# Three input loads moved beside the first bucket, and 50 scatters moved from a projection to a dense net

## The edit

The second edge list (two arrays of 128 KB) and the node features (3125 KB) are no longer loaded in the first stage. SyncE loads them in the block of the first bucket, ahead of the store that blanks the table. The third cut of the 256 scatters moves from 165 to 115: "head2" has 30 instead of 80, "net2" 141 instead of 91.

```diff
-def bucket(nc, c, kit, name, key_i, other_i, weight, table, places, deg=None, side=()):
+def bucket(nc, c, kit, name, key_i, other_i, weight, table, places, deg=None, side=(), loads=()):
...
-        weighs, lows, lowused, degs = (s.sem(n) for n in ("weighs", "lows", "lowused", "degs"))
+        weighs, lows, lowused, degs, fetched = (s.sem(n) for n in ("weighs", "lows", "lowused", "degs", "fetched"))
...
                 @block.sync
                 def _(sp):
+                    for to, given in loads:
+                        sp.dma_start(to, given).then_inc(fetched, 16)
                     sp.wait_ge(blank, 3)
                     sp.dma_start(table.by_lane(), table.rec[:]).then_inc(blanked, 16)
                     sp.wait_ge(blanked, 16)
+                    if loads:
+                        sp.wait_ge(fetched, 16 * len(loads))
...
-DST3_AT = (50, 85, 165)
+DST3_AT = (50, 85, 115)
...
                 kit = graph_constants(nc, o, c, CH0, [
-                    (src_i[:], I["src"]), (dst_i[:], I["dst"]), (weight[:], I["edge_weight"]),
-                    (src3_i[:], I["edge3_src"]), (dst3_i[:], I["edge3_dst"]), (as_tiles(x, D), by_tile(I["x"], D))])
-                bucket(nc, c, kit, "by_src", src_i, dst_i, weight, by_src, None, deg, side=[(by_src, 0, SRC_AT[0])])
+                    (src_i[:], I["src"]), (dst_i[:], I["dst"]), (weight[:], I["edge_weight"])])
+                bucket(nc, c, kit, "by_src", src_i, dst_i, weight, by_src, None, deg, side=[(by_src, 0, SRC_AT[0])],
+                       loads=[(src3_i[:], I["edge3_src"]), (dst3_i[:], I["edge3_dst"]), (as_tiles(x, D), by_tile(I["x"], D))])
```

## The program it belongs to

```python
edge_index = jnp.stack([src, dst])                       # 53125 edges
x = x + gnn0(layernorm(x), src, dst)
x = x + ffn0(layernorm(x))
x = x + gnn1(layernorm(x), edge_index)
x = x + ffn1(layernorm(x))
x = x + gnn2(layernorm(x), edge_index, edge_weight)      # GCN, then h = relu(h7 @ W1 + b1); h @ W2 + b2
x = x + ffn2(layernorm(x))                               # all tokens through 2 picked experts
x = x + gnn3(layernorm(x), edge_index)
x = x + ffn3(layernorm(x), L3_ffn_edge_index)            # routed by a graph attention over the second list
```

## Where the time went without the edit

| | us |
|---|---|
| median of 3 runs | 7130.37 (7130.19 to 7131.95) |
| the profiled execution's own time | 7131.22 |
| its span in the trace | 7129.4 |

### Its profile

One profiled execution on the slowest core, in us unless ns is written; L12 is line 12 of the kernel. 1 busy time (PEld: TensorE's weight loads), 2 busy tenths in 40 slices (PEclk: granted clock), 3 DMA queues, 4 the chain that ended last, 5 costly groups with the idle time before them and its releaser, 6 DMA issues. The chain is left out here.

```text
span 7129.4 us, 103812 instructions
## 1 busy us (share of the span) xinstructions
PE 4887.0 (69%) x24002; PEld 3751.7 (53%) x24003; DVE 4048.9 (57%) x13015; ACT 1357.5 (19%) x4594; POOL 3666.8 (51%) x4192
## 2 busy tenths in 40 slices
PE   5757886967888798749975554754444444668865
PEld 3116775636666677548863433643333333448854
DVE  7866664058999899750125553254444443666532
ACT  0000002133333222222220003220010002331111
POOL 3657773026666577501136776527757771770023
PEclk6876776989999899969987777865555555765587
DMA  0003333336666544115543331012221111110045
GB/s 29 2 19 105 104 105 74 105 101 200 210 211 212 140 128 128 47 35 192 194 147 102 104 105 28 15 36 52 53 41 28 26 26 24 8 8 0 0 153 170
DMA packets 333064, 617.83 MB, mean 87 GB/s; under 512 B 98778, under 2 KB 217499, under 8 KB 322672
## 3 DMA queue, kind: packets, MB, share of 16 engines
q0 software_dynamic: 154032, 314.79, 17.8%
q1 hardware_dynamic: 178620, 301.32, 12.9%
q10 hardware_dynamic: 260, 0.02, 0.0%
HBM read 506.86 MB, written 109.00 MB: 86 GB/s over the span
## 5 line engine op out<-in xcount | busy, mean ns | idle before, releaser
L752 PE MATMUL sum_ps<-sum_rows,sum_oh 128*125 128x256 f32 x1760 | 719.8, 540 | 372.9 <-DMA sum_rows<-z,sum_idx_s 247.3
L752 PEld LDWEIGHTS sum_ps<-sum_rows,sum_oh 128*125 128x125 f32 x1760 | 402.5, 258 | 483.3 <-issue 311.9
L247 POOL DMA_INDIRECT sorted_by_src<-graph_by_src_records,graph_by_src_row x416 | 427.7, 1028 | 296.7 <-issue 125.2
L1210 DVE TENSOR_REDUCE scores_top<-scores_ps 125x8 f32<-125x1024 f32 x440 | 534.6, 1217 | 45.8 <-PE scores_ps L1284 20.9
L616 POOL DMA_INDIRECT sum3a_rows<-z,sum3a_idx_s x440 | 417.1, 948 | 263.4 <-issue 133.2
L1098 POOL DMA_INDIRECT scores_rows<-kv,scores_idx_s x440 | 419.5, 953 | 255.7 <-issue 193.9
L616 POOL DMA_INDIRECT sum3b_rows<-z2t,sum3b_idx_s x440 | 416.1, 946 | 191.0 <-issue 126.5
L616 POOL DMA_INDIRECT sum_rows<-z,sum_idx_s x440 | 417.5, 949 | 157.0 <-issue 127.3
L616 POOL DMA_INDIRECT sum_rows<-y,sum_idx_s x440 | 417.0, 948 | 145.3 <-issue 118.8
L1280 PE MATMUL scores_ps<-scores_far,scores_away 128*125 128x512 bf16 x880 | 349.0, 397 | 144.0 <-DVE scores_top L1210 142.3
L752 PE MATMUL sum3b_ps<-sum3b_rows,sum3b_oh 128*125 128x64 f32 x880 | 211.7, 421 | 330.6 <-DMA sum3b_rows<-z2t,sum3b_idx_s 303.8
(11 more groups left out here) (650 smaller groups left out, 11919.1 us busy)
## 6 DMA issues: line engine op xcount, KB each, us to landing
net1r_w<-in_L_ffn_W SPq DMA_DIRECT2D x64, 1024.0 KB
v_sorted<-scores_rows SPq DMA_DIRECT2D x110, 512.0 KB, 4.8
att_rows<-v_sorted SPq DMA_DIRECT2D x110, 512.0 KB
net_w<-in_L_ffn_W SPq DMA_DIRECT2D x60, 512.0 KB
net_w<-in_L_ffn_w SPq DMA_DIRECT2D x16, 1024.0 KB
out<-net1r_y SPq DMA_DIRECT2D x32, 256.0 KB
out<-net_y SPq DMA_DIRECT2D x28, 256.0 KB
sum_rows<-y,sum_idx_s POOLq DMA_INDIRECT x440, 2.8
```

Of the source, the lines that this page charges most:

```text
L247: pool.indirect_dma_start(table.sorted_d, bass.IndirectOffsetOnAxis(ap=table.row[:, n:n + 1], axis=0), table.records[:, n * FIELDS:(n + 1) ...
L752: ins = nc.tensor.matmul(ps[st.slot % 2][:, u * 256:u * 256 + width], oh[st.slot][:, u * 128:u * 128 + P], rows[st.slot][:, u * width:(u + ...
L1210: V.tensor_reduce(top[st.slot % 2][:, u * heads:(u + 1) * heads], ps[u % 2][:].rearrange("p (h e) -> p h e", e=EC), AX.X, ALU.max).then_in ...
```

## Expected

Three stages separated by barriers were each judged by what ends them: loads at the start, ScalarE in the projection, GpSimd in the dense net. 25 + 60 - 15.5 = 69.5 us gained gave 7061 us, range 7048 to 7080.

## On the chip

The edit saved 0.98% of the run time.

| | before | after |
|---|---|---|
| median us | 7130.28 (7128.71 to 7131.95) | 7059.75 (7058.53 to 7060.2) |
| ratio of the times, 95% interval | | 0.9902 (0.9887 to 0.9917) |
| span of the profiled execution | 7129.4 | 7057.6 |
| mean granted TensorE clock | 0.755 | 0.758 |

The account below looks back on a forecast made before the run.

Parts of the forecast that it names:

- The start: First stage, up to the first bucket: bound by the loads, bucket to start at 8.3 instead of 33.35, 25 us gained.
- the features would not be missed in the bucket: First bucket: the features need about 28 us beside it, and nothing in it uses them.
- The store that waits behind the features: First bucket: the store that blanks the table waits behind the features with tens of microseconds to spare.
- The barrier: End of the first stage: the bucket should start about 1.7 us after the constants' compute ends at 6.6.
- The projection: Stage head2: with 50 fewer scatters at 1.26 us each, the next stage starts near 4399.5, 60 us gained.
- The dense net: Stage net2: fifty more scatters, 63 us, make GpSimd end it, next stage starts at 4688.3, 15.5 us lost.
- the time from the end of that record to the next stage: End of net2: from the last scatter to the following stage, taken as the same 8.9 us as in head2.
- The clock: TensorE in net2: at 0.50 instead of nearly 1.00, the time would be near 7230 us; chance of slower 0.02.
- The sum: Whole kernel: 25 + 60 - 15.5 = 69.5 us gained, from 7130.4 to 7061 us.

## Looking back

### Why the prediction was right

The main cause of the 70.5 us: two waits at stage ends were taken away, 26 us for the node features at the start and 61 us for GpSimd's scatters at the end of the projection, and one of 17 us came back, because the 50 moved scatters make GpSimd the last engine of the dense net. The kernel with only the loads moved took 7105.6 us (25.0 less than before), the one with only the scatters moved 7084.55 (46.1 less); both together gave 70.5.

- The start, forecast as 25 us gained, gave 25.8. The prediction took the first stage to be held by the load of the features, with its own compute over at 6.6 us. After the change the first bucket starts at 7.58 in place of 33.35. That the features would not be missed in the bucket held as well: with the loads moved alone, the stretch from the first to the second bucket stayed at 150.7 us. The store that waits behind the features landed at about 41 us, 25 us ahead of the first scatter. The barrier was guessed at 1.7 us and took 1.0.
- The projection, forecast as 60 us gained, gave 61.1 (131.2 to 70.1 us). With 30 scatters ScalarE's last copy ends the stage, as was said. That nothing more is to be had there was shown by a cut at 100: with 15 scatters the stage took 70.4 us.
- The dense net, forecast as 15.5 us lost, cost 17.1 (187.1 to 204.2 us). Its last scatter record ended as forecast relative to the first, 194.0 us later. The term that was mis-sized is the time from the end of that record to the next stage: taken as 8.9 us, the value of the projection with 80 scatters, it measured 10.2 with 141. It isn't a constant. In the projection it was 5.8 us with 43 scatters and 8.9 with 80, in the dense net 8.9 with 128 (where VectorE ends within about 0.5 us of GpSimd), 10.2 with 141 (three kernels agree) and 11.5 with 156. So it grows with the scatters within a stage, but their number alone doesn't set it: 80 in one stage and 128 in the other give the same.
- The clock, named as the strongest way to a slower kernel, did not move: the dense net's matmuls ran at a granted clock of 0.98 before and 0.99 after, the level of 2.4 GHz, and from the first matmul to VectorE's last sum it took 176.2 and 175.3 us. The stretches ahead of it, in which TensorE is nearly idle, show 0.50 (1.2 GHz) in both.
- The sum, 69.5 us, met 70.5. That closeness is partly luck. The two gains were forecast 0.8 and 1.1 us too small and the loss 1.6 us too small, and these nearly cancel; and the stages behind the dense net, which nothing touched, took 2454 us after against 2457 before, and from 2454 to 2462 in the other kernels that were run.

What the prediction used without saying what it is: one scatter in the dense net lasts 16.7 us, because VectorE adds the output bias at that time. It counted on from the end of the last record, which has this time in it, and so got the right number. Before the change this held time was hidden; after it, it is on the path: with VectorE's 50 bias additions left out, the dense net took 188.2 us in place of 204.2, that is 16.0 of the 17.1 us that the moved scatters cost. The Trainium skill, "SBUF — State Buffer", section "SBUF: two separate sides", says that a VectorE operation with two inputs in SBUF and a GpSimd operation that reads SBUF exclude each other for a whole instruction. The traces agree with the exclusion, though here the hold lasted over the whole run of additions and not over one of them: the scatter ends 0.8 us after the last of the back-to-back additions, and VectorE's later sums, whose product comes from PSUM, hold up no scatter.

The price of a scatter is thus 1.26 us, plus the growth of the wait behind the last one, only where GpSimd ends the stage. A cut at 128 (43 and 128 scatters) took 7052.8 us and a cut at 100 took 7080.5, against 7059.8 at 115: at 128 both stages end with GpSimd, the dense net by about 0.5 us only, and at 100 the projection has slack that nobody uses.

### What to carry to other kernels

Side work on a spare engine is free up to the point where that engine ends the stage, and costs its full time from there on; so read for each stage how long the spare engine could still run, its drain included, and fill the stages to that mark rather than evenly. A load that the next stage doesn't use belongs behind the barrier and not ahead of it, if what waits behind it on the same queue has slack. Before work is moved into a stage, look in it for single operations of the receiving engine that last many times their usual length: another engine may be holding it there, and once the moved work makes the receiving engine the last of the stage, that time is on the path.

### What the runs showed of the hardware

- A run of short VectorE operations with two SBUF inputs can hold one GpSimd scatter for its whole length, not only for one operation: 16.72 us beside 50 additions of about 0.4 us each that follow one another without a gap. It isn't quite fixed: 14.35 us in the kernel with the cut at 100, where four scatters started beside the additions before the long one and not two, and 17.11 us with the cut at 128 and with the scatters moved alone.
- Beside long operations the hold is one operation long. In the first bucket of the kernel after, three VectorE multiplications with both inputs in SBUF, 5.5 us each and back to back, hold three scatters one after the other, and each ends 0.8 to 0.9 us behind one of them. Why GpSimd gets in between operations of 5.5 us and not between those of 0.4 us was not tried.

```profile
68.77 16.55 DVE L442 TENSOR_TENSOR by_src_weighed<-by_src_member,by_src_w_b 128x10400 bf16<-128x10400 bf16 x3
68.84 6.33 POOL L247 DMA_INDIRECT sorted_by_src<-graph_by_src_records,graph_by_src_row  x1 [0.30 <-issue]
75.48 5.18 POOL L247 DMA_INDIRECT sorted_by_src<-graph_by_src_records,graph_by_src_row  x1 [0.30 <-issue]
80.97 5.18 POOL L247 DMA_INDIRECT sorted_by_src<-graph_by_src_records,graph_by_src_row  x1 [0.30 <-issue]
```

- GpSimd's scatter records run ahead of what a waiting engine sees. In the kernel after, the scatters land 2.1 us after their issue and DMA traffic stops about 1 us after the end of the last record (4593.4), yet the next stage starts 10.2 us after it. In the dense net this wait grew by 1.3 us from 128 to 141 scatters and by 1.4 from 141 to 156, in the projection by 3.2 us from 43 to 80. What happens in it was not tried. The DMA view from 4590 to 4606, slices of 0.4 us:

```profile
GB/s 5 0 0 5 0 0 4 1 0 2 3 0 0 0 0 0 0 0 0 0 0 0 0 0 0 0 0 0 0 0 0 0 0 0 0 0 77 69 54 56
```

- A store issued by SyncE behind the 3125 KB of features took 13.95 us to issue (12.93 with the loads moved alone), where it took 0.34 us in the kernel before, with nothing ahead of it.
